# Shifted scores issued in pairs, one exponential over two PSUM banks

### Which function is being tuned?

```python
def attention(x, Wq, Wdkv, Wuk, Wuv, ln_g, ln_b, Wo_h, Wo, bo):
    xh = x.reshape(Bx, Sx, H, HD).transpose(0, 2, 1, 3)
    c = jnp.einsum('bhsd,hld->bhsl', xh, Wdkv)
    ...                                     # layer norm of c over the latent, ln_g, ln_b
    absorbed = jnp.einsum('hij,hlj->hil', Wq, Wuk)
    q_lat = jnp.einsum('bhsd,hdl->bhsl', xh, absorbed)
    scores = jnp.einsum('bhsl,bhtl->bhst', q_lat, c)
    scores = scores * (1.0 / np.sqrt(L).astype(np.float32))
    scores = jnp.where(mask, scores, -jnp.inf)          # mask: lower triangle
    w = jax.nn.softmax(scores, axis=-1)
    v = jnp.einsum('bhsl,hld->bhsd', c, Wuv)
    oh = jnp.einsum('bhst,bhtd->bhsd', w, v)
    oh = jnp.einsum('bhsd,hed->bhse', oh, Wo_h)
    o = oh.transpose(0, 2, 1, 3).reshape(Bx, Sx, Ex)
    return o @ Wo.T + bo

x = x + layernorm(attention(layernorm(x), ...))
x = x + layernorm(ffn(layernorm(x), ...))   # down(silu(gate(x)) * up(x)), int8 weights
```

### What does the change do?

Of the ten shifted units, those of an even slot k and of k + 1 are now both issued in slot k, one after the other, and slot k + 1 has none. ScalarE waits for both and takes one exponential of 1024 columns over banks 2 and 3 into the two neighbouring parts of the buffer. Its increment of the semaphore is 2. The wait of a shifted unit (`wait(pe, b_exp, v - 1)`) stands as it was.

```diff
             def exps(n, k):
 
                 v = B_COUNT * n + k
-                act.wait_ge(b_done, v + 1)
+                act.wait_ge(b_done, v + 2)
                 if v == 0:
                     act.wait_ge(setup_dve, nth(SETUP_DVE, "bounds"))
                 wait(act, c_done, n - 1)
-                act.activation(prob[:, n % 2, k, :], bank(2 + v % 2), ACT.Exp, scale=kscale[:, 2:3])\
-                    .then_inc(b_exp, 1)
+                act.activation(prob[:, n % 2, k:k + 2, :], PS[:, 2:4, :], ACT.Exp, scale=kscale[:, 2:3])\
+                    .then_inc(b_exp, 2)
...
                 n, k = divmod(slot - B_AT, ASLOTS)
-                if 0 <= n < QUADS and k < B_COUNT:
+                if 0 <= n < QUADS and k < B_COUNT and k % 2 == 0:
                     exps(n, k)
...
                 n, k = divmod(slot - B_AT, ASLOTS)
-                if 0 <= n < QUADS and k < B_COUNT:
+                if 0 <= n < QUADS and k < B_COUNT and k % 2 == 0:
                     shifted(n, k)
+                    shifted(n, k + 1)
```

### What does the profiler show before the change?

How to read it: one execution, slowest core, us unless ns; L and a number is a source line. 1 busy time by engine, 2 the same in 40 slices (tenths; PEclk the granted TensorE clock), 3 DMA queues, 4 the chain that set the end, 5 groups by cost and what they waited for, 6 DMA issues and landing times.

```text
span 677.8 us, 12577 instructions
## 1 busy us (share of the span) xinstructions
PE 635.9 (94%) x4618; PEld 383.3 (57%) x4618; DVE 440.8 (65%) x868; ACT 353.7 (52%) x582; POOL 361.6 (53%) x456
## 2 busy tenths in 40 slices
PE   7769989999999999989999999999999999999995
PEld 6646455555544444334444444578846885488842
DVE  4978777666777888865565567566674667466622
ACT  3554666666655655555344442367623773267610
POOL 5785567776674555554355545977532343224321
PEclk9999999999999999989999999999999999999999
DMA  9454334333233333443115100000001000000001
GB/s 226 110 141 122 106 100 122 88 80 79 80 97 96 84 90 81 126 133 102 32 31 141 32 0 1 38 26 1 1 17 48 1 1 1 32 32 1 1 16 46
DMA packets 55644, 43.44 MB, mean 64 GB/s; under 512 B 31200, under 2 KB 45600, under 8 KB 55584
## 3 DMA queue, kind: packets, MB, share of 16 engines
q1 hardware_dynamic: 51072, 36.19, 19.3%
q0 software_dynamic: 3232, 6.29, 3.2%
q10 hardware_dynamic: 1280, 0.16, 0.2%
HBM read 26.77 MB, written 12.71 MB: 58 GB/s over the span
## 4 chain that ended last, share of the span: by engine, by line
PE 72%; DVE 12%; POOL 5%; issue 5%; ACT 5%; DMA 1%; SPq 0%; POOLq 0%; ACTq 0%; DVEq 0%
PE PS L1668 20%; PE PS L1718 11%; PE PS L1534 10%; PE PS L1546 7%; PE PS L1567 7%; PE PS L1489 4%; DVE rowmax L1129 3%; PE PS L1406 3%; PE PS L1507 2%; DVE REG_W L1056 1%; PE PS L1491 1%; ACT REG_P L805 1%; PE PS L1510 1%; PE PS L1558 1%; PE PS L1435 1%
## 5 line engine op out<-in xcount | busy, mean ns | idle before, releaser
L805 ACT ACTIVATE REG_P<-PS,kscale 128x512 f32<-128x512 f32 x160 | 107.1, 690 | 88.5 <-PE PS L1507 52.8
L1129 DVE TENSOR_REDUCE rowmax<-PS 128x1 f32<-128x512 f32 (+3 forms) x176 | 108.7, 632 | 62.8 <-PE PS L1491 62.5
L1668 PE MATMUL PS<-OT,REG_W 128*128 128x256 f16 x1152 | 132.1, 273 | 1.6 <-ACT STK L906 1.2
L1668 PEld LDWEIGHTS PS<-OT,REG_W 128*128 128x128 f16 x1152 | 112.0, 98 | 18.2 <-issue 2.5
L577 POOL TENSOR_SCALAR_AFFINE_SELECT REG_P<-REG_P 128x256 f32<-128x256 f32 (+1 forms) x160 | 59.7, 378 | 74.3 <-ACT REG_P L805 73.7
L1489 PE MATMUL PS<-STK 96*128 96x512 f16 (+3 forms) x256 | 64.6, 304 | 6.2 <-DVE rowmax L1129 4.4
L1546 PE MATMUL PS<-WoT,OT 128*128 128x512 f32 x128 | 64.9, 601 | 1.0 <-DVE REG_W L1072 0.6
L1567 PE MATMUL PS<-OT,REG_W 128*128 128x512 f16 x256 | 59.5, 379 | 0.0
L1718 PE MATMUL PS<-REG_P 128*128 128x512 f16 x192 | 57.1, 379 | 0.4 <-POOL REG_P L715 0.4
L1718 PE MATMUL PS<-STK,REG_P 128*128 128x512 f16 x192 | 57.1, 379 | 0.0
L710 POOL TENSOR_TENSOR REG_P<-w_e,REG_P 128x512 f16<-128x512 f32 x24 | 27.8, 1158 | 45.9 <-ACT REG_P L937 45.9
(11 more groups left out here) (189 smaller groups left out, 1248.5 us busy)
## 6 DMA issues: line engine op xcount, KB each, us to landing
REG_W<-in_L_attn_x SPq DMA_DIRECT2D x32, 256.0 KB, 2.9
STK<-SX SPq DMA_DIRECT2D x48, 128.0 KB, 3.0
STK<-SK SPq DMA_DIRECT2D x48, 128.0 KB, 3.4
SX<-REG_W SPq DMA_DIRECT2D x16, 256.0 KB, 3.3
SK<-REG_W SPq DMA_DIRECT2D x16, 256.0 KB, 2.3
out_x<-WoT SPq DMA_DIRECT2D x16, 256.0 KB, 2.0
REG_W<-in_L_ffn_w_gate POOLq DMA_DIRECT2D x4, 512.0 KB, 3.4
REG_W<-in_L_ffn_w_up POOLq DMA_DIRECT2D x4, 512.0 KB, 3.5
```

What stands on the lines that cost most here:

```text
L805: act.activation(prob[:, n % 2, k, :], bank(2 + v % 2), ACT.Exp, scale=kscale[:, 2:3])\
L1129: dve.tensor_reduce(rowmax[:, n % 2, heads[0]:heads[-1] + 1, s], PS[:, u % 2, 0:len(heads) * w].rearrange("p (i c) -> p i c", c=w), AX.X, ...
L1668: last = pe.matmul(dst[:, m, :].rearrange("p (s t) -> p s t", t=P), w(m, kk), xs(kk, part), start=(start and m + kk + part == 0), stop=(m ...
```

### What were the times without the change?

| | before |
|---|---|
| median of 3 runs | 680.3 us (679.56 to 680.72) |
| profiled execution | 679.52 us, span 677.8 us |
| PE (TensorE matmul) busy | 635.9 us, 94% |
| DVE (VectorE) busy | 440.8 us, 65% |
| ACT (ScalarE) busy | 353.7 us, 52% |
| POOL (GpSimd) busy | 361.6 us, 53% |
| exponentials (L805), 160 of 128x512 | 107.1 us, 690 ns each; 70.7 to 321.8 us of the span |
| from 100 to 150 us of the span | PE busy 46.53 of 50 us, ACT 33.71, DVE 35.99 |
| from 250 to 300 us | PE busy 45.38 of 50 us, ACT 28.67, DVE 40.55 |
| chain that ended last, by engine | PE 72%, DVE 12%, POOL 5%, issue 5%, ACT 5% |

### What did the forecast say?

TensorE was taken to bound the kernel. 11 us (unit 6) + 3.5 (unit 8 to 0) - 3 (key product) - 3 (odd units) - 3 (VectorE waits) = +5.5 us, giving 685.8 us, range 678.5 to 693.

### Did it help?

The edit cost 2.0% of the run time.

| | before | after |
|---|---|---|
| median of 4 runs | 680.28 us (679.56 to 680.72) | 693.2 us (690.68 to 696.18) |
| ratio | | 1.0195, 95% interval 1.0168 to 1.0223 |
| profiled execution | 679.52 us, span 677.8 us | 692.13 us, span 690.4 us |
| PE busy | 635.9 us | 637.9 us |
| ACT busy | 353.7 us | 342.1 us |

The account below looks back on a forecast made before the run.

Parts of the forecast that it names:

- the direction: Whole kernel: slower by over 0.2%, chance 0.72; within 0.2%, 0.09; faster by over 0.2%, 0.19.
- What bounds: TensorE busy 46.5 of 50 us, ScalarE 33.7; ScalarE's saving, 14 us in all, nearly all off the path.
- The exponential of 1024 columns at about 1.2 us: ScalarE's merged exponential: about 1.2 us against twice 0.69, saving some 0.18 us on each of 80 pairs.
- 0.7 us of new wait at unit 6 in each of 16 quads, 11 us: TensorE at unit 6 waits for the exponential over 4 and 5: some 0.7 us per quad, 11 us.
- 0.4 us from unit 8 to unit 0 in nine quads: From unit 8 to the next quad's unit 0: 0.4 us lost in about nine quads, 3.5 us.
- What is given back at the key product, 3.5 us: Exponential of unit 3 no longer ahead of the copy the key product awaits: gives back most of 3.5 us.
- The other relief, half of 6.0 us of waits put down to the odd units: Waits of odd units for ScalarE go: perhaps half of 6.0 us, counted as 3 us.

### Why was the prediction wrong?

The main cause of the measured outcome: with the change, ScalarE's copy of the raw values (the values of a later token tile, out of PSUM bank 7) stands behind the exponential of two units instead of one, and TensorE's next transposes, into that bank, wait for that copy, 0.8 us in each of eight quads. This made the way from the quad's first product with the values (512 columns, behind unit 6) to its second (384 columns) 0.97 us longer per quad, 8 of the 12.6 us between the two profiles; the prediction had no term for it. With the copy moved ahead of the exponential and nothing else, this was gone to the hundredth (8.65 us again) and the kernel took 684.4 us instead of 693.2; the same move in the kernel before changed nothing (ratio 1.0006, 0.9983 to 1.0029). The forecast was slower by 5.5 us, 685.8 us with a range up to 693.0; the direction held, the size and most of its parts did not. Step by step:

- **What bounds.** TensorE bounds, ScalarE's savings are off the path: right. ScalarE's busy time fell by 11.6 us, and the kernel became slower.
- **The exponential of 1024 columns at about 1.2 us.** It took 1.11, and one of 512 took 0.69. The Trainium skill, "ScalarE: Activation LUTs", section "What ACT_TABLE_LOAD costs", gives an activation with one pointer operand about 280 ns and 0.833 ns a column; the estimate by it is 0.71 and 1.13 us, and the trace's 0.69 and 1.11 lie some 2% below.
- **0.7 us of new wait at unit 6 in each of 16 quads, 11 us.** The pair turned round in 1.85 us, as reckoned (1.9), but this step failed at its base. The 1.17 us that I had read from unit 4 to unit 6 came from a quad in which TensorE had already waited 1.34 us for ScalarE a moment earlier, at the key product (L1435, part of the projections of later tokens). Three quads of the kernel before were so, and two more took 1.19 us without that wait. In the other five of the first eight the way was 1.72 us with a wait of 0.56 us in it, because ScalarE is still at the copy of the finished quad when unit 4 is done (its exponential starts 0.96 us behind the unit's start, 0.43 in the quad that I read); there the loss was 0.13 us and not 0.7. In quads 10 to 14 the way from unit 4 to unit 6 did grow by 0.64 us, but in quads 10 to 12 the way from the first to the second product shrank by 0.43 (10.07 to 9.64), net 0.21. Over all 16 quads the way from unit 4 to unit 6 grew by 7.6 us and not by 11, and not all of that was lost. Moving the first product ahead of unit 6, which took this wait away, brought 0.36 us in an early quad: VectorE's transpose held TensorE next.
- **0.4 us from unit 8 to unit 0 in nine quads.** The size was right, 0.46 us, though 0.22 of it is a longer wait for VectorE's row maxima (0.43 us, 0.21 before) and not one for the exponential. But it cost nothing of its own: with the copy moved ahead this gap stayed at 1.95 us, and the way from the first to the second product was still 8.65 us long, as in the kernel before. The wait of 0.29 us for VectorE at the transposes of L1390, which went, and other slack took it up.
- **What is given back at the key product, 3.5 us.** These three waits did go, as forecast. The other relief, half of 6.0 us of waits put down to the odd units, did not come: all ten of these waits stood at unit 6, an even one, and they rose to 13.8 us.
- **What was left out.** The prediction looked at one copy that would no longer stand behind an exponential, and not at the other, which now stood behind a longer one. The copy ended 3.09 us after the start of unit 8 before the change and 4.23 us after it with the change: 0.46 us from the later unit 0, 0.26 because the exponential starts only when both units are done, 0.42 from its length. With two single exponentials in place of the merged one it was 3.88 us, and the kernel took 684.3 us. The Trainium skill, "Perfetto Trace Analysis", section "Tensor Engine Instruction (MATMUL, LD_WEIGHTS)", says that ScalarE's and VectorE's queues are strictly first in, first out. The traces agree: the copy started 0.10 us ahead of the exponential's end and no earlier, though its input had been ready since the product ahead of unit 8 and ScalarE had stood idle for 0.82 us ahead of that exponential.

The change does not pay without this cost either. With the copy ahead, the merged exponential leaves the kernel 0.6% slower than before (1.0063, 1.0038 to 1.0087); with the exponentials single as well, at the same time as before (1.0008, 0.9978 to 1.0038). Of the 12.6 us between the two profiles, 10.0 lie behind the first product with the values, and 1.0 more between the first shifted unit and that product (8.17 us, 8.16 in a second profile of the same kernel, against 7.19 and 7.18 in the two profiles without the change). The other 1.6 us lie ahead of the change's first instruction and are not shown to be its doing: from 8 to 12 us of the span the granted clock was 0.59 in the kernel after and 1.00 in the kernel before, but 0.57 in the kernel before with only the copy moved, and the two profiles without the change had their first exponential at 70.7 and at 75.4 us.

### What carries over to other kernels?

When instructions are merged on an engine that is not the bottleneck, ask of everything behind them in that engine's queue who waits for it; work that is ready early and holds up the bottleneck belongs ahead of the long instruction. Read a gap from several periods of a loop and look for a wait just ahead of it: a single period may have paid elsewhere. And a long wait in the list is no price: 13.8 us stood at unit 6, but taking that wait away brought a third of a microsecond in an early quad and nothing in a late one, while the 6.4 us at the transposes were worth 8 and more.

### What did the runs show of the hardware?

One activation read two neighbouring PSUM banks in 1.11 us; two of 512 columns in a row took 1.27 us together, so merging saves 0.16 us and not the whole difference to twice 0.69.

The granted clock fell to 0.50 of full speed, from 2.4 to 1.2 GHz, for some 8 us after TensorE, waiting for a DMA, had been busy for 0.64 us of 4, in a part of the kernel that no variant touches; with and without the change the first exponential began between 70.7 and 75.8 us. The Trainium skill, "TensorE: Matmul & The Clock Gate", section "What's actually happening", calls the low clock the default that activity lifts, and says that the number of matmuls at it, at a kernel's start, varies from run to run of the same kernel. The 0.50 after idle time agrees, and so do the first 12 us of the span, where the granted clock from 8 to 12 us was 0.59 in one profile of the changed kernel and 1.00 in the other.
